# The kept sum and the skip term enter PSUM behind a later unit, and the transform stage turns its data on the chip

## What was changed

In the scan stage the skip term or the earlier sum no longer opens the PSUM sum of a group: the transposed product of unit 0 does (`start=True` for the first of every four blocks of tokens), and the skip term or earlier sum is added behind the sum of unit 7, or behind that of unit 10 in the groups where rows are projected for the next pair of directions (in the queue it is step 8, or 11). The load of a later source moves from step 0 to step 4, since its slot is read for longer. In the transform stage the first transform now has the data as the stationary operand, so that its result comes out by channels; VectorE writes it with the image's axes exchanged, TensorE transposes it back to tokens, ScalarE copies it to SBUF, and the second transform reads that. The scratch tensor in device memory and its store and loads are gone. The router's matmuls (`logits_of`) are a step of their own in TensorE's queue, apart from the transposes in front of them.

```diff
@@ -439,6 +439,7 @@
     ROWS = MEMBER + 2 * NST + R
     PAIR = 2 * DB
     DT_AT, DELTA_AT, TURN_AT, XP_AT, BT_AT, TAB_AT, TAB_SPAN = 1, 6, 10, (3, 6), 12, 3, 25
+    SUM_AT, SUM_AT_XP = 8, 11
     with ExitStack() as ctx:
         numbers = []
@@ -618,9 +619,9 @@
                 g, n = unit(U)
                 b, k, c = info(g)
                 kq = g // DB
-                if n == 0 and g >= 1 and g + SRC - 1 < NG:
+                if n == 4 and g >= 1 and g + SRC - 1 < NG:
                     sp.wait_ge(s_dtx, g)
-                    sp.wait_ge(s_ns, NST * (g - 1) + 1)
+                    sp.wait_ge(s_ns, NST * (g - 1) + SUM_AT_XP + 1)
                     if g >= 3 and (g + SRC - 1) % DB == 0:
                         sp.wait_ge(s_xp, 2 * ((g - 1) // PAIR) + 2)
                     source_in(g + SRC - 1)
@@ -703,30 +704,24 @@
                 _, _, c = info(g)
                 for t in range(TB):
                     pe.matmul(yps[:, t, :], src[:, g % SRC, t * P:(t + 1) * P], skip[:, c, :],
-                              start=(t % 4 == 0), stop=False, skip_group_check=True)
+                              start=False, stop=False, skip_group_check=True)
             def earlier_sum(g):
                 if g % PAIR < DB:
                     pe.wait_ge(s_yld[g % DB], 64 * (g // PAIR // 2 + 1))
                 for h in range(2):
                     tokens = slice(h * TB // 2, (h + 1) * TB // 2)
-                    pe.matmul(yps[:, tokens, :], ident[:], sums(g % DB)[:, tokens], start=True, stop=False,
+                    pe.matmul(yps[:, tokens, :], ident[:], sums(g % DB)[:, tokens], start=False, stop=False,
                               skip_group_check=True)
             def nsum(U):
                 g, n = unit(U)
-                _, k, _ = info(g)
-                if n == 0:
-                    if g > 0:
-                        drained(pe, g - 1)
-                    if k == 0:
-                        skip_term(g)
-                    else:
-                        earlier_sum(g)
+                if n == 0 and g > 0:
+                    drained(pe, g - 1)
                 wait_hc(pe, U)
                 for t in range(TB):
                     mm = pe.matmul(yps[:, t, :], hc[:, U % HCS, t * P:(t + 1) * P], ident[:],
-                                   start=False, stop=(n == NST - 1),
+                                   start=(n == 0 and t % 4 == 0), stop=(n == NST - 1),
                                    is_transpose=True, skip_group_check=True)
                 mm.then_inc(s_ns, 1)
@@ -747,6 +742,11 @@
                     inputs(U + 2)
                 if 1 <= U <= NU and is_v(U - 1):
                     nsum(U - 1)
+                if 0 <= U < NU and n == (SUM_AT_XP if g % PAIR == PAIR - 2 else SUM_AT):
+                    if info(g)[1] == 0:
+                        skip_term(g)
+                    else:
+                        earlier_sum(g)
                 if U >= 0 and g + 1 < NG:
                     if n == DT_AT:
                         dt_rows(g + 1)
@@ -1596,7 +1596,9 @@
-def dct_stage(nc, dctw_d, dcth_d, x2_d, g_d, rw_d, lower_d, ident, x1, tokens, gates, ranks):
+def dct_stage(nc, dctw_d, dcth_d, x2_d, rw_d, lower_d, ident, x1, tokens, gates, ranks):
+
+
@@ -1605,8 +1607,8 @@
     TB = L // P
     HB = TB // 2
     GB = 2 * TB
-    STEPS = (("w", 0), ("w", 1), ("w", 2), ("h", 0), ("w", 3), ("h", 1), ("r", 0), ("h", 2), ("r", 1), ("h", 3),
-             ("r", 2), ("r", 3))
+    STEPS = (("w", 0), ("w", 1), ("t", 0), ("w", 2), ("t", 1), ("h", 0), ("w", 3), ("t", 2), ("h", 1), ("t", 3),
+             ("r", 0), ("h", 2), ("r", 1), ("l", 0), ("h", 3), ("r", 2), ("l", 1), ("r", 3), ("l", 2), ("l", 3))
     TILES3 = 3
     with ExitStack() as ctx:
         def sb(name, shape, dt=F32):
@@ -1623,8 +1625,8 @@
         rw = sb("rw", [P, CB, NE])
         lower = sb("lower", [P, NE, NE])
         v = sb("v", [P, 2, TB, C])
-        g = sb("g", [P, 2, TB, C])
-        gw = sb("gw", [P, B, TB, C])
+        gt = sb("gt", [P, 2, CB, L])
+        gw = sb("gw", [P, 2, TB, C])
         xw = sb("xw", [P, B, TB, C])
         tnb = sb("tnb", [P, CB, L])
         bst = sb("bst", [P, 2, TB, 6])
@@ -1644,14 +1646,14 @@
         s_w, s_cst = sem("weights_in"), sem("consts")
         s_st, s_mv, s_sd, s_rs, s_nm = [[sem(f"norm{r}_{n}") for r in range(2)] for n in
                                        ("stats", "meanvar", "dev", "rdev", "shift")]
-        s_v, s_wp, s_g, s_gst = sem("v"), sem("w_transformed"), sem("g"), sem("g_stored")
-        s_gw = [sem(f"g_turned_in{i}") for i in range(B)]
+        s_v, s_wp, s_gt0, s_gp, s_gw = (sem("v"), sem("w_transformed"), sem("g_by_channels"), sem("g_turned_psum"),
+                                        sem("g_by_tokens"))
         s_xw = [sem(f"x_turned_in{i}") for i in range(B)]
         s_hp, s_x3, s_tok, s_tp, s_tn = sem("h_transformed"), sem("x3"), sem("tokens"), sem("tokens_turned"), sem("tn")
         s_lg, s_ex, s_gt, s_gr, s_gate = [sem(n) for n in ("logits", "exp", "gate_step", "gate_scale", "gates")]
         GS = 12
-        freed = {"w": s_g, "h": s_x3, "r": s_tn}
-        order = [(k, i, h) for k, i in STEPS for h in range(2)]
+        freed = {"w": s_gt0, "t": s_gw, "h": s_x3, "r": s_tn}
+        order = [(k, i, h) for k, i in STEPS if k in freed for h in range(2)]
         def logits(k):
@@ -1685,16 +1687,8 @@
                 for w in range(4):
                     sp.dma_start(xw[w * W:(w + 1) * W, i], turned(x2_d[i], w)).then_inc(s_xw[i], 16)
-            x_in(0)
-            x_in(1)
             for i in range(B):
-                sp.wait_ge(s_g, 2 * i + 2)
-                sp.dma_start(g_d[i].rearrange("(t p) c -> p t c", p=P), g[:, i % 2]).then_inc(s_gst, 16)
-                sp.wait_ge(s_gst, 16 * i + 16)
-                for w in range(4):
-                    sp.dma_start(gw[w * W:(w + 1) * W, i], turned(g_d[i], w)).then_inc(s_gw[i], 16)
-                if i + 2 < B:
-                    x_in(i + 2)
+                x_in(i)
         @block.tensor
         def _(pe):
@@ -1703,15 +1697,27 @@
                     pe.wait_ge(s_v, TB * i + HB * (h + 1))
                     wait_tile(pe, "w", i, h)
                     for t in range(HB):
-                        mm = pe.matmul(rows("w", i, h)[:, t, :], dctw[:], v[:, i % 2, h * HB + t, :], start=True, stop=True)
+                        for c in range(CB):
+                            mm = pe.matmul(tile("w", i, h)[:, (c * HB + t) * P:(c * HB + t + 1) * P],
+                                           v[:, i % 2, h * HB + t, c * P:(c + 1) * P], dctw[:], start=True, stop=True)
                     mm.then_inc(s_wp, 1)
+            def turn_back(i):
+                pe.wait_ge(s_gt0, 2 * i + 2)
+                for h in range(2):
+                    wait_tile(pe, "t", i, h)
+                    for t in range(HB):
+                        for c in range(CB):
+                            mm = pe.transpose(rows("t", i, h)[:, t, c * P:(c + 1) * P],
+                                              gt[:, i % 2, c, (h * HB + t) * P:(h * HB + t + 1) * P], ident[:])
+                    mm.then_inc(s_gp, 1)
+
             def along_h(i):
-                pe.wait_ge(s_gw[i], 64)
                 for h in range(2):
+                    pe.wait_ge(s_gw, 2 * i + h + 1)
                     wait_tile(pe, "h", i, h)
                     for t in range(HB):
-                        mm = pe.matmul(rows("h", i, h)[:, t, :], dcth[:], gw[:, i, h * HB + t, :], start=True, stop=True)
+                        mm = pe.matmul(rows("h", i, h)[:, t, :], dcth[:], gw[:, i % 2, h * HB + t, :], start=True, stop=True)
                     mm.then_inc(s_hp, 1)
             def route(i):
@@ -1723,6 +1729,8 @@
                             mm = pe.transpose(tile("r", i, h)[:, (c * HB + t) * P:(c * HB + t + 1) * P],
                                               tokens[:, i * TB + h * HB + t, c * P:(c + 1) * P], ident[:])
                     mm.then_inc(s_tp, 1)
+
+            def logits_of(i):
                 for h in range(2):
                     pe.wait_ge(s_tn, 2 * i + h + 1)
                     for t in range(h * HB, (h + 1) * HB):
@@ -1735,10 +1743,14 @@
             for k, i in STEPS:
                 if k == "w":
                     along_w(i)
+                elif k == "t":
+                    turn_back(i)
                 elif k == "h":
                     along_h(i)
+                elif k == "r":
+                    route(i)
                 else:
-                    route(i)
+                    logits_of(i)
         @block.scalar
         def _(act):
@@ -1754,6 +1766,13 @@
                     act.activation(v[:, i % 2, t, :], x1[:, i * TB + t, :], ACT.Identity, scale=rs[:, 0, i % 2, t:t + 1],
                                    bias=nm[:, 0, i % 2, t:t + 1]).then_inc(s_v, 1)
+            def back(i):
+                if i >= 2:
+                    act.wait_ge(s_hp, 2 * (i - 1))
+                for h in range(2):
```

(42 more changed lines are left out.)

## The computation

```python
def step(h, inp):                       # layer 0, the scan, per image and direction k
    x_l, dt_l, B_l, C_l = inp
    da = jnp.exp(dt_l[..., None] * A)
    h = da * h + (dt_l * x_l)[..., None] * B_l[:, :, None, :]
    y = jnp.einsum('bkdn,bkn->bkd', h, C_l)        # sum over the 16 states n
    return (h, y)
...
ys = ys + Ds[None, :, :, None] * xs                # the skip term
y = ys[:, 0] + untr(ys[:, 1]) + jnp.flip(ys[:, 2], -1) + untr(jnp.flip(ys[:, 3], -1))
...
def _L1_conv_ref(x):                    # layer 1, the transform
    y = jnp.einsum('bchw,vw->bchv', x, Wx)
    return jnp.einsum('bchv,kh->bckv', y, Wy)
...
x = x + _L1_conv_ref(_ln_c(x))
t = _to_tokens(x)
logits = _ln_t(t).reshape(-1, C) @ router_w.T      # then softmax, the two best of 8 experts
```

## Baseline

| what | value |
|---|---|
| time, median of 3 runs | 4868.9 us (4852.56 to 4873.3) |
| profiled execution: its own time / span of the profile | 4862.98 us / 4861.2 us |
| mean granted TensorE clock, share of full speed | 0.941 |
| PE busy / VectorE / ScalarE / GpSimd | 4086.2 us (84%) / 3639.4 (75%) / 2819.7 (58%) / 3051.4 (63%) |
| VectorE scans, all units (L966) | 640 x 2274 ns and 384 x 2273 ns |
| VectorE products of V units (L974) | 384 x 1225 ns |
| GpSimd products (L918) / inputs of V units (L911) | 640 x 2363 ns / 384 x 2371 ns |
| TensorE matmuls into `sc_yps` of the sum (L728) | 8192 x 275 ns |
| TensorE matmuls of the inputs (L698) | 10240 x 280 ns |

### Its profile

One profiled execution on the slowest core, in us unless ns is written; L12 is line 12 of the kernel. 1 busy time (PEld: TensorE's weight loads), 2 busy tenths in 40 slices (PEclk: granted clock), 3 DMA queues, 4 the chain that ended last, 5 costly groups with the idle time before them and its releaser, 6 DMA issues. The chain is left out here.

```text
span 4861.2 us, 75650 instructions
## 1 busy us (share of the span) xinstructions
PE 4086.2 (84%) x28448; PEld 3588.4 (74%) x28448; DVE 3639.4 (75%) x3292; ACT 2819.7 (58%) x4362; POOL 3051.4 (63%) x1453
## 2 busy tenths in 40 slices
PE   8878988988888988988988888857999986099994
PEld 4367777778777777777787777746888875099994
DVE  5669999999999999999999999932333334167773
ACT  5566576567567567567566567443444443067672
POOL 0069999999999999999999999900000000544445
PEclk9989999999999999999999999977999996599996
DMA  2466676666766666676666666642100013356563
GB/s 113 173 202 225 226 235 223 218 231 222 231 232 221 219 226 222 224 236 223 218 229 229 226 225 219 200 173 88 65 9 5 9 27 88 115 199 222 207 220 111
DMA packets 298967, 873.70 MB, mean 180 GB/s; under 512 B 29866, under 2 KB 116786, under 8 KB 289698
## 3 DMA queue, kind: packets, MB, share of 16 engines
q1 hardware_dynamic: 280994, 764.53, 47.2%
q0 software_dynamic: 17664, 105.02, 5.8%
HBM read 779.25 MB, written 90.18 MB: 179 GB/s over the span
## 5 line engine op out<-in xcount | busy, mean ns | idle before, releaser
L918 POOL TENSOR_TENSOR sc_hc<-sc_hst,sc_crow 128x1024 f32<-128x1024 f32 x640 | 1507.3, 2363 | 198.8 <-DVE sc_hst L966 174.9
L966 DVE TENSOR_TENSOR_SCAN sc_hst<-sc_da,sc_ring 128x1024 f32<-128x1024 f32 x640 | 1441.7, 2274 | 148.4 <-ACT sc_ring L838 108.2
L698 PE MATMUL sc_ring<-sc_table,sc_ut 128*128 128x128 f32 x10240 | 1282.7, 280 | 77.9 <-DVE sc_hst L966 40.7
L728 PE MATMUL sc_yps<-keep_identity,sc_hc 128*128 128x128 f32 x8192 | 1037.3, 275 | 315.2 <-POOL sc_hc L918 315.1
L698 PEld LDWEIGHTS sc_ring<-sc_table,sc_ut 128*128 128x128 f32 x10240 | 1223.6, 196 | 100.2 <-issue 51.8
L728 PEld LDWEIGHTS sc_yps<-keep_identity,sc_hc 128*128 128x128 f32 x8192 | 915.0, 141 | 397.2 <-POOL sc_hc L918 363.9
L911 POOL TENSOR_TENSOR sc_dbx<-sc_dtx,sc_brow 128x1024 f32<-128x1024 f32 x384 | 910.4, 2371 | 261.0 <-DVE sc_dtx L947 261.0
L838 ACT ACTIVATE sc_da<-sc_dt,sc_nega 128x1024 f32<-128x1024 f32 x640 | 728.3, 1143 | 300.2 <-DVE sc_hst L966 294.7
L966 DVE TENSOR_TENSOR_SCAN sc_ring<-sc_ring,sc_dbx 128x1024 f32<-128x1024 f32 x384 | 872.7, 2273 | 4.3 <-ACT sc_ring L838 3.6
L838 ACT ACTIVATE sc_ring<-sc_dt,sc_nega 128x1024 f32<-128x1024 f32 x384 | 427.9, 1114 | 612.7 <-DVE sc_hst L966 332.4
L974 DVE TENSOR_TENSOR sc_hc<-sc_ring,sc_crow 128x1024 f32<-128x1024 f32 x384 | 470.3, 1225 | 17.8 <-DVE sc_ring L966 3.6
(11 more groups left out here) (216 smaller groups left out, 4998.0 us busy)
## 6 DMA issues: line engine op xcount, KB each, us to landing
sc_crow<-scratch_rows SPq DMA_DIRECT2D x1024, 512.0 KB, 4.8
sc_brow<-scratch_rows SPq DMA_DIRECT2D x96, 512.0 KB, 6.0
sc_src<-scratch_xc SPq DMA_DIRECT2D x64, 512.0 KB, 5.8
scratch_sorted<-so_zero SPq DMA_DIRECT2D x40, 256.0 KB, 4.7
mo_xr<-scratch_sorted SPq DMA_DIRECT2D x40, 256.0 KB, 2.8
scratch_y<-mo_yo SPq DMA_DIRECT2D x40, 256.0 KB
scratch_sz<-fr_sz SPq DMA_DIRECT2D x4, 2048.0 KB, 6.5
scratch_xc<-fr_xco SPq DMA_DIRECT2D x4, 2048.0 KB, 7.5
```

What stands on the lines that cost most here:

```text
L698: mm = pe.matmul(out[:, t * P:(t + 1) * P], ut[:, g % 2, t, :], table[:, r, t, :], start=True, stop=True)
L728: mm = pe.matmul(yps[:, t, :], hc[:, U % HCS, t * P:(t + 1) * P], ident[:], start=False, stop=(n == NST - 1), is_transpose=True, skip_grou ...
L918: pool.tensor_tensor(hc[:, U % HCS, :], hst[:, grank(U) % HS, :], crow[:, U % CRING, :], ALU.mult).then_inc(s_hg, 1)
L966: dve.tensor_tensor_scan(ordered(out), ordered(decay), ordered(inputs), 0.0, ALU.mult, ALU.add).then_inc(s_h, 1)
```

## Measured

Run time went down by 1.1%.

The changed kernel took 4806.23 us (4802.37 to 4815.49), against 4868.98 us before (4852.56 to 4873.3). The ratio of the runs is 0.989, with a 95% interval of 0.9862 to 0.9918: it is faster, by 1.1%. The medians differ by 62.7 us and the profiled executions by 53.1 us (4861.2 less 4808.1), about half of the 120 us that were forecast.

A forecast was written before the change was run, and what follows sets the result against it. The prediction took VectorE to set the scan stage's pace, about 43.7 us of a 45.2 us group. It took 90 us (scan stage) and 30 us (transform stage) off 4868.9 us, giving 4749 us, range 4712 to 4808.

The forecast's parts named there:

- 1.4 us back for each of 64 groups: Scan stage, in front of unit 4: most of a 1.94 us wait goes, 90 us in all.
- will give some waits back: Scan stage: GpSimd, 18 operations of 2.37 us a group, stands close behind VectorE and returns some waits; not sized separately.
- 65 waits of 108.2 us in all: Scan stage: waits like the 1.94 us one in front of unit 4, 65 times, 108.2 us over the stage.
- the 43.7 us of VectorE's work in a group: Scan stage: VectorE's scans and products take about 43.7 us of a 45.2 us group, so it sets the pace.
- The sum fits behind unit 7 nearly unseen: Scan stage, behind unit 7: 1.9 us of moved TensorE work should fit there unseen.
- The rival: Scan stage: moved sum makes the same wait behind unit 7; with GpSimd's queue and turning costs, 4895 us; slower had 0.03.
- The transform stage: Device-memory trip and logits between images go, VectorE starts sooner: 30 us off about 140.
- the 9 to 18 us that were forecast: Transform stage: TensorE gains 64 transposes, costing 9 to 18 us at its lower clock.
- the 6.8 us that the wait for the weights showed: Transform stage: VectorE's start is no longer held 6.8 us by the weights.

## Afterwards

### Why the prediction was right in its direction and wrong in its size

**The main cause.** The change took 62.7 us off (4868.98 to 4806.23 us), where 120 us were forecast. In the scan stage it did remove most of the wait at which it aims: of each group of 16 units (one for a state) VectorE lost 1.75 us in front of unit 4 before and 0.44 us after. GpSimd then gave a good part of it back. With GpSimd's two operations on the step sizes of the next group done on half of the tokens only, which leaves it 2.2 us of work less per group (twice 2.37 less 1.28 us), the changed kernel took 4769.9 us, 36 us less, and the kernel before took 4844.6 us, 18 us less than the 4862.4 us that it took untouched beside it. So the same relief is worth twice as much behind the change. It takes the losses that are new in front of units 10, 11 and 12 away almost whole: 0.66 us per group with the change, 0.06 us with the short operations, 0.04 us before the change; 0.60 us in each of 64 groups make 38 us. (The two operations on half of the tokens also moved other losses: 0.34 us more per group in front of units 4, 8 and 9, and 0.31 us less in front of the rest.)

**The term that was mis-sized: 1.4 us back for each of 64 groups.** The whole stage gave 0.45 us per group (2.53 us lost before, 2.08 after), 29 us instead of 90. The wait itself shrank by 1.31 us, so the reason given for it was right: four matmuls of the earlier sum stood ahead of the inputs of unit 4 in TensorE's queue. What failed was to price the give-back from the one place alone. The prediction said that GpSimd "will give some waits back" and put that, with the time until the tile of unit 4 is free, into the 0.54 us between 1.94 and 1.4. The give-back outside unit 4 was 0.86 us per group more: 0.42 us in front of unit 10, 0.21 in front of units 11 and 12, 0.18 in front of units 8 and 9, and 0.05 in the rest. The 0.6 us in front of units 10 to 12 go when GpSimd's two operations are shortened, so for that much of the 0.86 us its lateness is shown to be the cause. The measured time lies inside the stated range of 4712 to 4808 us, but by 2 us only, and with its largest term too large by a factor of three.

**Two readings that came out nearly right by luck.** The prediction took 65 waits of 108.2 us in all, which the profile puts down to ScalarE, for the waits in front of unit 4. Of them 54 (94.2 us) stand there; 9 more in front of unit 4 (12.4 us) go by the name "issue", and the rest of the 65 stand in front of other units, so that 63 waits of 106.6 us were there. ScalarE's decay of unit 4 had indeed ended 4.1 us before VectorE was free, in the mean. And the 43.7 us of VectorE's work in a group add up recorded durations, which overlap: the least distances between scans make 42.5 us. So 2.53 us were lost in a group and not 1.5, and the wait in front of unit 4 was 1.75 us of them, not all.

**How it could have been read.** GpSimd's 18 operations of 2.37 us make 42.6 us in a group, and VectorE's shortest group is 42.5 us: the two engines are equally long. The Trainium skill, "Perfetto Trace Analysis", section "Identifying the Most-Contended Engine", ranks VectorE, ScalarE and GpSimd by their occupancy. Ranked so in one stretch of the scan stage before, VectorE comes first with 94.5% and GpSimd stands right behind it with 92.3%; the trace agrees with that rank, as VectorE sets the pace and GpSimd is what it meets next.

These are the rows of that stretch, before and then after (us, then busy us of PE, PEld, DVE, ACT and POOL, granted clock, DMA share, GB/s):

```profile
1000.00:1100.00 100.00, 86.64 (x709) 80.42 (x708) 94.48 (x50) 64.66 (x92) 92.31 (x41) 0.99 0.67 223
```

```profile
1000.00:1100.00 100.00, 86.52 (x711) 80.69 (x710) 95.19 (x49) 64.18 (x87) 92.55 (x40) 0.98 0.63 218
```

Equal totals don't say where the slack is, though. GpSimd stood still for 3.0 us of a group before and still for 2.5 us after, but nearly all of that in front of its products of units 0, 3 and 14; from its product of unit 4 to that of unit 12 it stood 0.2 us before and 0.1 us after. GpSimd's products between 1000 and 2000 us, before and then after (the last numbers are the time that it stood still before them, and for what):

```profile
L918 POOL TENSOR_TENSOR sc_hc<-sc_hst,sc_crow 128x1024 f32<-128x1024 f32 x223 | 525.1, 2363 | 68.2 <-DVE sc_hst L966 59.0 <-PE sc_yps L728 4.8 <-DMA sc_crow<-scratch_rows 3.7
```

```profile
L918 POOL TENSOR_TENSOR sc_hc<-sc_hst,sc_crow 128x1024 f32<-128x1024 f32 x225 | 530.7, 2366 | 55.0 <-DVE sc_hst L966 50.3 <-PE sc_yps L723 2.9 <-DMA sc_crow<-scratch_rows 0.9
```

The slack at one place could be read from the trace before: GpSimd's input for unit 10 ended 1.13 us before VectorE could use it, in the mean of all groups. The change brings VectorE past unit 4 1.31 us sooner, while GpSimd works through from there without a gap; after the change the input ends 0.02 us after VectorE is free, and VectorE loses 0.42 us in the mean (being early in one group doesn't pay for being late in another). GpSimd's product of unit 4 shows the same 1.3 us: it began 0.78 us after the end of its scan before and 2.10 us after.

**A smaller cause: the granted clock at units 8 and 9.** The losses there rose from 0.15 to 0.33 us per group, about 12 us over the stage, and neither leaving out the moved matmuls nor the short operations nor both brought them down (0.38, 0.45 and 0.48 us). The 0.15 us are the 8 groups in which rows are projected, with 1.21 us each, in every kernel alike. The rise is where TensorE's granted clock was low: of the other groups but the first, 15 had a stretch at 0.50 (1.2 GHz) between the scans of unit 6 and unit 9, and lost 0.76 us each; the other 40 lost nothing. In the kernel before none of these groups had such a stretch there. Ahead of it TensorE stands still in front of its sum of unit 4, for GpSimd's product: 2.20 us in the mean, where it was 1.05 us before. One of these places in the changed kernel, TensorE and then VectorE:

```profile
1549.15 1.09 PE L723 MATMUL sc_yps<-keep_identity,sc_hc 128*128 128x128 f32 x8 [2.52 <-POOL sc_hc L918]
1550.08 3.30 PE L699 MATMUL sc_ring<-sc_table,sc_ut 128*128 128x128 f32 x16
```

```profile
1556.42 2.29 DVE L966 TENSOR_TENSOR_SCAN sc_hst<-sc_da,sc_ring 128x1024 f32<-128x1024 f32 x1 [0.53 <-issue]
```

and the clock there (columns as above; the granted clock is 0.53):

```profile
1551.00:1554.00 3.00, 3.00 (x17) 3.00 (x16) 2.97 (x3) 3.00 (x9) 2.92 (x3) 0.53 0.78 273
```

The inputs of unit 8 took 3.30 us instead of 1.95 us, and the scan of unit 9 waited 0.53 us. Over the scan stage the time at 0.50 grew from 70 us before the change to 119 us after it. It grew further in the kernels that left work out, and took back part of their gain: to 174 us without the moved matmuls, 183 us with the short operations (where the 18 groups with a low clock ahead of unit 4 lost 1.77 us there and the other 45 lost 0.19 us), and 211 us with both. That the low clock costs these 12 us, and that the standing still brings it, is read from the traces; no run changed one of them alone.

**The sum fits behind unit 7 nearly unseen: right.** With its matmuls left out altogether the changed kernel took 4816.9 us, not less than with them (ratios 0.9905 and 0.989, intervals overlapping), and with the short GpSimd operations as well 4761.1 against 4769.9 us, so that it costs 9 us at most. The rival, that the moved sum makes its wait again, is refuted.

**Place matters as much as load.** With GpSimd's two operations two units later in its queue, and nothing left out, the kernel took 4935.2 us, 129 us more. The wait in front of unit 10 went, but GpSimd's product of unit 8 came late, TensorE stood for it 2.24 us with the inputs of unit 12 behind it in its queue, and VectorE waited for those: 1.33 us per group in front of units 11 and 12, where it was 0.24. As much again, 1.52 instead of 0.37 us per group, was lost in front of units 0 and 1, most of it in 35 groups in which the granted clock was low there; the stage had 231 us at 0.50. Neither of the two outcomes that were expected came, 20 us less if only the place of the operations counts and within 15 us if only GpSimd's whole load does: the same load at another place costs twice what the change gained.

**The transform stage: nearly right.** 30 us were forecast; the profile shows 26 us and the kernel with only the scan part changed (4830.8 us against 4806.2) shows 25. The parts: images 1 to 3 followed each other by about 23.4 us and now by about 14 us, so from the first residual to the last it is 43.7 us instead of 66.2. Held against that, VectorE's turning copy takes 1.94 us instead of 1.22, and from the first statistics to the first residual it takes 31.5 us instead of 28.5, since the data now pass TensorE and ScalarE once more (the 64 transposes took 9.2 us, at the low end of the 9 to 18 us that were forecast). VectorE's start is 3.4 us sooner and not the 6.8 us that the wait for the weights showed: the end of the stage before holds it now. The remaining 3 us lie behind the last residual. The clock changed too, which was not foreseen; what it is worth in the 26 us no run separates. The 32 router matmuls of each of the first two images took 3.64 us at a granted clock of 1.0 (2.4 GHz), after three stretches of 20 us in which TensorE was busy for 15.4, 15.6 and 12.8 us; the last two took 6.83 and 6.99 us at 0.50 (1.2 GHz), after TensorE had stood 2.27 and 2.62 us in front of its last transposes. Before the change all four took 6.8 to 7.0 us, three of them after it had stood 8.6 us. The Trainium skill, "TensorE: Matmul & The Clock Gate", section "What's actually happening", says that the gate knows these two levels and that the idle state is the slow one; the trace agrees.

**What stays open.** In front of unit 4, 0.44 us per group stay. The trace says that TensorE's inputs come last there, 0.20 us after VectorE is free in the mean; which work ahead of them in its queue is to blame was not tried. That GpSimd's other 16 operations would give more back if shortened was not tried either, nor was a kernel in which TensorE doesn't stand still in front of its sum of unit 4.

### What to carry to other kernels

Before pricing the removal of a wait on the pacing engine, add up the work per round of every other engine, and where one is nearly as long, look for the smallest margin by which each of its results comes early: what is removed beyond that margin can turn into a new wait (here 1.13 us of margin in the mean, 1.31 us removed, and 0.42 us of new wait). Such a mean margin is a warning and not a price, since rounds that are early don't pay for rounds that are late; and slack that the engine has at another point of the round (2.5 us here) is of no use at this one. An engine that is late can show up under another's name, where a third engine stands in a queue for it; so follow the queue one step back before moving its work, and measure a move of order by itself, as a shift by two units cost 129 us here. And where TensorE stands still more, compare its granted clock and its durations behind that place too.

### What the runs showed of the hardware

- VectorE's copy of 128x1024 elements from PSUM took 1.22 us with a contiguous destination and 1.94 us when it wrote with the image's axes exchanged (one element every 32, that is 128 bytes). The Trainium skill, "SBUF — State Buffer", section "Door 1: The DMA port swizzle", says that an access that crosses to a new 16-byte line pays a penalty; the sizes here go that way, though no run here varied the stride.
- After TensorE had stood still for 2.52 us its granted clock fell to 0.50, 1.3 us after it had taken up work again, and the 16 matmuls of 128x128 that took 1.95 us elsewhere took 3.30 us.
- GpSimd's operation on two inputs took 2.37 us for 128x1024 elements and 1.28 us for 128x512, while VectorE's product of 128x1024 took 1.22 us. The Trainium skill, "GPSIMD Engine Reference", section "4.1 Engine selection", puts GpSimd at about half of VectorE's speed there; the trace agrees.
- VectorE's back-to-back scans of 128x1024 start 2.18 us apart at best, though each is recorded with 2.27 us: records overlap by 0.09 us, so busy times of such a chain add up to more than its length.
